# A graph layer on one core: 13 counted and 22 gathered chunks to a block, three pair buffers, another order of slots in the front

### What does this kernel compute?

```python
h = jnp.maximum(_layernorm(x, axis=-1), 0.0)
degs = segment_sum(ones, dst, N)
norm = jnp.maximum(degs, 1.0) ** (-0.5)
edge_in = jnp.concatenate([h[dst], h[src]], axis=-1)
msg = edge_in @ W.T + b
msg = (norm[src] * norm[dst])[:, None] * msg
out = x + segment_sum(msg, dst, N)
```

### Which lines change?

A block has 13 counted chunks and two groups of 11 gathered ones, 35 in all. There are 44 blocks instead of 43, 991 gathered chunks instead of 1,047, and 1,716 build products instead of 1,548; the first group still has 12 gathered chunks, and the tail group 11 instead of 3. The pair one-hots have three buffers instead of two, and VectorE may write them one further ahead. The rows of A are 136 wide instead of 128, and A's two buffers reach past the first half of the large SBUF tensor. In the front, the tables that say in which slot each step is issued are new, and GpSimd's list work is put into functions that it calls in another order.

```diff
-    SPLITS_TO = [min(max(0, u - 1), max(0, (u - SPLIT_FROM) * 13 // 10)) for u in range(NU + 1)]
+    SPLIT_AT = [8, 9, 9, 9, 10, 11, 12, 12, 14, 16, 16, 17, 18, 18, 18, 19, 19, 20, 20, 21, 22, 24, 25, 26, 26, 27, 28, 28, 28, 28]
+    SPLITS = [[e for e in range(NU + 2) if SPLIT_AT[e] == u] for u in range(NU + 1)]
-    CUT_AT = {2: 0, 8: 1, 11: 2, 14: 3}
-    HOT_AT = {3: 1, 9: 2, 12: 3}
-    COUNT_END = {1: 0, 7: 1, 10: 2, 13: 3}
-    TURN_END = {3: 0, 9: 1, 12: 2, 15: 3}
-    DEG_AT = {4: 0, 10: 1, 13: 2, 16: 3}
-    NORM_AT = {5: 0, 11: 1, 14: 2, 17: 3}
-    STATS_AT = {0: 1, 1: 2, 4: 3, 6: 4, 7: 5, 8: 6}
-    BASE_AT, CHECK_REL_AT, CHECK_AT, SUM_AT, FLAG_END = 0, 7, 14, 20, 22
+    COUNT_END = {1: 0, 6: 1, 10: 2, 17: 3}
+    CUT_AT = {3: 0, 9: 1, 13: 2, 18: 3}
+    HOT_AT = {5: 1, 9: 2, 16: 3}
+    TURN_END = {3: 0, 9: 1, 14: 2, 18: 3}
+    DEG_AT = {5: 0, 9: 1, 15: 2, 19: 3}
+    NORM_AT = {8: 0, 10: 1, 19: 2, 24: 3}
+    STATS_AT = {1: (1, 2, 3), 3: (4,), 7: (5,), 8: (6,)}
+    PARTS_AT = {8: (0, 2), 11: (2, 3), 19: (3, 4), 20: (4, 6), 25: (6, 7)}
+    BASE_AT, CHECK_REL_AT, CHECK_AT, SUM_AT, FLAG_END = 0, 1, 6, 9, 21
-    GR = 12
-    GP = 12
+    GS = (11, 11)
+    GATHERED = sum(GS)
+    FIRST = 12
+    GP = 13
-    K = NR * GR + GP
-    CS = N1 * GR
+    K = GATHERED + GP
+    CS = N1 * FIRST
+    PITCH = P + 8
...
-        return [(s + 1, q) for q in ((0, 1, 2, 3, 4, 5, 6), (7, 8, 9, 10, 11))[i]]
+        return [(s + 1, q) for q in ((0, 1, 2, 3, 4, 5, 6), (7, 8, 9, 10, 11, 12))[i]]
-        return {12: range(12), 7: (0, 1, 3, 5, 7, 8, 10), 5: (0, 2, 3, 5, 7), 0: ()}[len(BUILDS[r])]
+        return {13: (0, 0, 1, 2, 3, 4, 5, 6, 7, 8, 9, 10, 11), 7: (0, 1, 3, 4, 6, 7, 9), 6: (0, 1, 3, 4, 6, 8), 0: ()}[len(BUILDS[r])]
...
-        n, m = GR * NR, GR * i + j
-        return HI * m // n, HI * (m + 1) // n
+        n, m = GATHERED, GAT[i] + j
+        return (HI * m // n, HI * (m + 1) // n) if j < GS[i] else (0, 0)
...
-        PAIR = [in_x(HI * W14 // 2).bitcast(bf16) for _ in range(2)]
+        PAIR = [in_x(HI * W14 // 2).bitcast(bf16) for _ in range(3)]
...
-            for i in range(2):
-                means(i)
-                centred_rows(i)
-            variances(0)
             pool.wait_ge(dst_ready, 1)
             U.tensor_tensor(rel, dstT[:, :], rel, ALU.subtract).then_inc(rel_ready, 1)
+            means(0)
+            centred_rows(0)
+            means(1)
+            centred_rows(1)
+            variances(0)
             means(2)
+            list_places()
+            means(3)
+            means(4)
+            block_columns()
             centred_rows(2)
...
+            variances(1)
+            means(5)
             centred_rows(3)
+            means(6)
             variances(2)
+            variances(3)
+            block_gaps()
+            centred_rows(4)
+            centred_rows(5)
+            nodes_of_places()
             centred_rows(6)
...
-                    if m >= 2:
-                        dve.wait_ge(built, 3 * (m - 1))
-                    V.tensor_scalar(PAIR[m % 2].rearrange("p (h w) -> p h w", w=W14), IOTA[:, :, 0:W14],
+                    if m >= 3:
+                        dve.wait_ge(built, 3 * (m - 2))
+                    V.tensor_scalar(PAIR[m % 3].rearrange("p (h w) -> p h w", w=W14), IOTA[:, :, 0:W14],
...
-                                while pairs < min(B0[r] + n + 2, len(ALL_BUILDS)):
+                                while pairs < min(B0[r] + n + 3, len(ALL_BUILDS)):
...
-                        if j % 4 == 3:
-                            for jj in range(j - 3, j + 1):
-                                if jj < k:
-                                    gathered(r, jj)
+                        if j < k and (j % 4 == 3 or j == k - 1):
+                            for jj in range(j // 4 * 4, min(j + 1, k)):
+                                gathered(r, jj)
```

More of the change, by code:

```diff
@@ L64, in gnn_layer @@
     HALVES_TO = [sum(1 for h in HALVES if h[0] < u) for u in range(NU + 1)]
-    SPLIT_FROM = 6
-    SPLITS_TO = [min(max(0, u - 1), max(0, (u - SPLIT_FROM) * 13 // 10)) for u in range(NU + 1)]
-    SPLITS = [list(range(SPLITS_TO[u], SPLITS_TO[u + 1])) for u in range(NU)]
-    SPLITS.append(list(range(SPLITS_TO[NU], NU + 2)))
-    CUT_AT = {2: 0, 8: 1, 11: 2, 14: 3}
-    HOT_AT = {3: 1, 9: 2, 12: 3}
-    COUNT_END = {1: 0, 7: 1, 10: 2, 13: 3}
-    TURN_END = {3: 0, 9: 1, 12: 2, 15: 3}
-    DEG_AT = {4: 0, 10: 1, 13: 2, 16: 3}
-    NORM_AT = {5: 0, 11: 1, 14: 2, 17: 3}
-    STATS_AT = {0: 1, 1: 2, 4: 3, 6: 4, 7: 5, 8: 6}
-    BASE_AT, CHECK_REL_AT, CHECK_AT, SUM_AT, FLAG_END = 0, 7, 14, 20, 22
-    GR = 12
-    GP = 12
+    SPLIT_AT = [8, 9, 9, 9, 10, 11, 12, 12, 14, 16, 16, 17, 18, 18, 18, 19, 19, 20, 20, 21, 22, 24, 25, 26, 26, 27, 28, 28, 28, 28]
[11 more added lines that the diff above has]
+    GATHERED = sum(GS)
+    GAT = [sum(GS[:i]) for i in range(len(GS))]
+    FIRST = 12
+    GP = 13
     W14 = 14
-    NR = 2
+    NR = len(GS)
     N1 = 1
@@ L89, in gnn_layer @@
     H3ROW = 388
-    K = NR * GR + GP
-    CS = N1 * GR
+    K = GATHERED + GP
+    CS = N1 * FIRST
     S = (REAL_CH - CS) // K
     CT = CS + S * K
-    TAIL = [(c, min(GR, REAL_CH - c)) for c in range(CT, REAL_CH, GR)]
-    RG = [(GR * r, GR) for r in range(N1)]
-    RG += [(CS + K * s + GR * i, GR) for s in range(S) for i in range(NR)]
+    TAIL = [(c, min(FIRST, REAL_CH - c)) for c in range(CT, REAL_CH, FIRST)]
+    RG = [(FIRST * r, FIRST) for r in range(N1)]
+    RG += [(CS + K * s + GAT[i], GS[i]) for s in range(S) for i in range(NR)]
     RG += TAIL
-    PB = [CS + K * s + GR * NR for s in range(S)]
+    PB = [CS + K * s + GATHERED for s in range(S)]
     R0 = [sum(k for _, k in RG[:r]) for r in range(len(RG) + 1)]
@@ L101, in gnn_layer @@
     CLEAR = 100
-    LAST_OFF = P - W14
+    PITCH = P + 8
+    LAST_OFF = PITCH - W14
     FIRST_OFF = CLEAR - W14
@@ L232, in gnn_layer @@
         first_i, beyond = rel.bitcast(i32), rel[:, 0:S * GP].rearrange("p (s k) -> p s k", k=GP)
-        passed = rel[:, 0:S * (GP + 1)].rearrange("p (s k) -> p s k", k=GP + 1)
-        AW = HI * P // 2
+        passed, ahead = (rel[:, i * S * (GP + 1):(i + 1) * S * (GP + 1)].rearrange("p (s k) -> p s k", k=GP + 1) for i in range(2))
+        AW = HI * PITCH // 2
         A0_STORED = sum(1 for i in range(PASSES) if CUTS[i] * D < AW)
-        A = [EX[:, i * AW:(i + 1) * AW].bitcast(bf16).rearrange("p (h c) -> p h c", c=P) for i in range(2)]
-        carve = [0]
+        A = [XE[:, i * AW:(i + 1) * AW].bitcast(bf16).rearrange("p (h c) -> p h c", c=PITCH) for i in range(2)]
+        carve = [2 * AW - XW]
         def in_x(words):
@@ L248, in gnn_layer @@
         G = in_x(SLOTS * H3ROW // 2).bitcast(bf16).rearrange("p (j r) -> p j r", r=H3ROW)
-        OH = [in_x(GR * P // 2).bitcast(bf16).rearrange("p (j n) -> p j n", n=P) for _ in range(2)]
+        OH = [in_x(FIRST * P // 2).bitcast(bf16).rearrange("p (j n) -> p j n", n=P) for _ in range(2)]
         OHL = [in_x(GP * P // 2).bitcast(bf16).rearrange("p (j n) -> p j n", n=P) for _ in range(2)]
-        PAIR = [in_x(HI * W14 // 2).bitcast(bf16) for _ in range(2)]
+        PAIR = [in_x(HI * W14 // 2).bitcast(bf16) for _ in range(3)]
         IOTA = in_x(HI * 16 // 2).bitcast(f16).rearrange("p (h w) -> p h w", w=16)
@@ L256, in gnn_layer @@
         t1 = in_x(D)
-        x_st = [in_x(D) for _ in range(3)]
+        x_st = [sb(f"x_st{i}", [P, D], f32) for i in range(3)]
         z_st = [in_x(D) for _ in range(3)]
@@ L279, in gnn_layer @@
         a_first_i = sb("a_first_i", [P, 2], i32)
-        limits = sb("limits", [P, 4], f32)
-        outside = sb("outside", [P, 9], f32)
+        limits = sb("limits", [P, 5], f32)
+        outside = sb("outside", [P, 10], f32)
         flag = sb("flag", [1, 2], f32)
@@ L289, in gnn_layer @@
         ones = sb("ones", [1, P], f32)
-        zero_row = sb("zero_row", [1, P], f32)
+        zero_row = last_row[0:1, :]
         gcar = [0]
@@ L610, in variances, with list_places @@
                 U.tensor_tensor(var[:, s], var[:, s], dif[:, s], ALU.add).then_inc(var_ready, 1)
-            for i in range(2):
-                means(i)
-                centred_rows(i)
-            variances(0)
+            places = in_steps(rel2)[:, :, GATHERED:K]
+            bases = in_steps(base)[:, :, GATHERED:K]
+            def list_places():
+                pool.wait_ge(base_ready, 1)
+                U.tensor_tensor(rel2[:, 0:CS].rearrange("p (r k) -> p r k", k=FIRST), dstT[:, 0:CS].rearrange("p (r k) -> p r k", k=FIRST),
+                                base[:, 0:CS:FIRST].unsqueeze(2).broadcast_to([P, N1, FIRST]), ALU.subtract)
+                for i in range(NR):
+                    U.tensor_tensor(in_steps(rel2)[:, :, GAT[i]:GAT[i] + GS[i]], in_steps(dstT)[:, :, GAT[i]:GAT[i] + GS[i]],
+                                    in_steps(base)[:, :, GAT[i]:GAT[i] + 1].broadcast_to([P, S, GS[i]]), ALU.subtract)
+                for c0, k in TAIL:
```

(101 more changed lines are left out.)

### What did one profiled run look like?

The page is one execution under the profiler, slowest core; times in us unless marked ns, Lnnn a source line. Parts: engine busy times, 40 slices in busy tenths (PEclk is TensorE's granted clock), DMA queues, the critical chain, the costliest instruction groups (busy, mean ns, idle before and its releaser), DMA issues.

```text
span 1522.4 us, 27755 instructions
## 1 busy us (share of the span) xinstructions
PE 1377.6 (90%) x8258; PEld 816.9 (54%) x8258; DVE 915.4 (60%) x1957; ACT 858.6 (56%) x1726; POOL 1117.4 (73%) x1181
## 2 busy tenths in 40 slices
PE   6676499999999999999999999999999999999997
PEld 4555155555555555555555555555555555555554
DVE  8987755655556565656565655555565556565643
ACT  4448555555566555655665566555665556556550
POOL 5773477777777777777777777777777777777775
PEclk9869799999999999999999999999999999999999
DMA  8116733333333333333333333333333333333332
GB/s 216 48 59 180 188 85 94 93 94 89 100 90 93 90 94 94 92 92 93 95 94 93 90 99 88 95 90 98 90 93 89 95 93 94 95 92 97 89 95 77
DMA packets 119510, 149.42 MB, mean 98 GB/s; under 512 B 21964, under 2 KB 101516, under 8 KB 119166
## 3 DMA queue, kind: packets, MB, share of 16 engines
q0 software_dynamic: 50256, 104.06, 27.1%
q1 hardware_dynamic: 69104, 43.57, 10.5%
HBM read 124.99 MB, written 22.56 MB: 97 GB/s over the span
## 4 chain that ended last, share of the span: by engine, by line
PE 74%; DVE 13%; ACT 5%; issue 3%; POOL 3%; ACTq 1%; DMA 1%; POOLq 0%; DVEq 0%; SPq 0%
PE bank L1428 39%; PE bank L1419 18%; PE bank L1408 11%; PE bank L1439 5%; DVE XE L1183 3%; ACT XE L843 2%; POOL XE L682 2%; DVE XE L1178 2%; DVE HB L932 2%; DVE XE L1163 2%; DVE XE L1177 1%; DVE XE L1179 1%; ACTq L838 1%; DVE HB L921 1%; ACT XE L740 1%
## 5 line engine op out<-in xcount | busy, mean ns | idle before, releaser
L682 POOL DMA_INDIRECT XE<-table,srci x1047 | 1024.9, 979 | 359.4 <-issue 293.9
L843 ACT CAST XE<-bank 128x462 f32 (+1 forms) x1548 | 767.4, 581 | 553.3 <-PE bank L1419 552.9
L1428 PE MATMUL bank<-HB,XE 128*128 128x387 bf16 x4214 | 805.5, 327 | 1.2 <-ACT XE L843 1.2
L1428 PEld LDWEIGHTS bank<-HB,XE 128*128 128x128 bf16 x4214 | 409.1, 97 | 293.4 <-ACT XE L843 1.4
L1419 PE MATMUL bank<-XE 128*128 128x462 bf16 (+1 forms) x1548 | 401.3, 358 | 73.6 <-DVE XE L1163 67.2
L1163 DVE TENSOR_SCALAR XE<-XE,rel 128x1372 bf16<-128x1372 f16 x516 | 303.9, 603 | 247.3 <-PE bank L1419 245.7
L1419 PEld LDWEIGHTS bank<-XE 128*128 128x128 bf16 x1548 | 147.0, 97 | 236.3 <-DVE XE L1163 75.3
L1408 PE MATMUL bank<-XE 128*128 128x387 bf16 x1047 | 217.4, 328 | 3.9 <-DMA XE<-table,srci 3.9
L1177 DVE COPY XE<-bank 128x129 f32<-128x129 f32 x131 | 37.9, 289 | 294.3 <-PE bank L1408 287.4
L1148 DVE TENSOR_TENSOR XE<-bank,rel 128x1536 bf16<-128x1536 f32 x88 | 152.7, 1735 | 0.0
L1408 PEld LDWEIGHTS bank<-XE 128*128 128x128 bf16 x1047 | 101.3, 97 | 77.8 <-DMA XE<-table,srci 6.6
(11 more groups left out here) (155 smaller groups left out, 463.2 us busy)
## 6 DMA issues: line engine op xcount, KB each, us to landing
XE<-table,srci POOLq DMA_INDIRECT x1047, 2.7
XE<-in_x SPq DMA_DIRECT2D x97, 64.0 KB
XE<-own_rows SPq DMA_DIRECT2D x97, 64.0 KB
out_nodes<-XE SPq DMA_DIRECT2D x97, 64.0 KB, 1.7
table<-HB SPq DMA_DIRECT2D x4, 1358.0 KB, 13.2
XE<-in_x SPq DMA_DIRECT2D x6, 896.0 KB, 11.0
own_rows<-XE SPq DMA_DIRECT2D x5, 896.0 KB, 3.8
table<-HB SPq DMA_DIRECT2D x6, 388.0 KB, 7.4
```

Of the source, the lines that this page charges most:

```text
L682: pool.indirect_dma_start(G[:, n % SLOTS, :], None, table3[:, :], bass.IndirectOffsetOnAxis(ap=srci[:, c0 + j:c0 + j + 1], axis=0)).then_i ...
L843: A_.copy(A[s % 2][:, h0:h1, bass.ds(column, W14)], BUILD[i][:, 0:(h1 - h0) * W14].rearrange("p (h w) -> p h w", w=W14)).then_inc(counts_m ...
L1428: last = T.matmul(DENSE[s % 2][:, 0:3 * (D + 1)], A[s % 2][:, h, :], H3[:, h, 0:3 * (D + 1)], start=(h == 0), stop=(h == HI - 1), skip_gro ...
```

### How fast was the old version?

| what | before |
|---|---|
| profiled execution | 1524.35 us, span 1522.4 us |
| TensorE busy | 1377.6 us (90%) |
| GpSimd busy | 1117.4 us (73%) |
| VectorE busy | 915.4 us (60%) |
| ScalarE busy | 858.6 us (56%) |
| TensorE busy, 0 to 100 / 100 to 200 us | 65.27 / 63.91 us |
| TensorE busy, 400 to 700 us | 284.68 us |
| granted clock, 0 to 100 / 100 to 200 / 400 to 700 us | 0.83 / 0.81 / 1.00 |
| TensorE's waits for gathered rows, 1500 to 1516 us | 0.89, 0.62, 0.89, 0.32, 0.90, 0.31 us |

### Did it help?

Run time stayed within half a per cent, up by 0.21%.

The kernel takes 1526.94 us, the median of 12 runs (1525.67 to 1528.4), against 1523.01 us for the kernel before (12 runs): a ratio of 1.0021, 95% interval [1.0012, 1.0029]. It is slower by 0.2%. The profiled execution's span is 1525.5 us, against 1522.4.

The account below looks back on a forecast made before the run. TensorE was taken to set the block loop's pace, with GpSimd close behind before the change. Loop -10, end -3 and front -2 us summed to about -15, shaded to -13: 1512 us, 1496 to 1530 in 8 cases of 10.

Parts of the forecast that it names:

- ScalarE's wait of 0.6 us a block: In the block loop, TensorE waits 0.6 us a block for ScalarE's copies, at five pairs of builds in neighbouring slots.
- A block of 29.9 us, 10 us less over the loop: TensorE's block: 29.3 us of products plus 0.6 of waits; 43 blocks at 29.9 against 42 at 30.84 give -10 us.
- The pair wait goes with a third buffer: In the block loop, TensorE's 1.43 us wait for a pair one-hot that VectorE writes late disappears, two one-hots standing ready.
- GpSimd close behind TensorE, at 30.0 us a block, and no limit after the change: GpSimd's 24 gathers take 30.0 us a block before; 22 at 1.25 take 27.5 us after and no longer limit.
- The end, 3 us shorter: After the loop, most of 4 us of waits for gathers goes and six products add 1.0 us: -3 us.
- The front, 2 us shorter, a guess: Before the first block, an order with earlier range checks gains 2 us, net of a 13th build.
- The 13th build ahead of the first block: In the front, one more build before the first block adds 1.5 us.
- The strongest way to slower: In the block loop, the pair wait only moves slot: 31.0 us a block, about 1560 us; any slowdown over 0.2%: 0.19.

### Why was the prediction wrong?

It forecast 1512 us, faster; the time was 1526.94, inside the range given (1496 to 1530) and on the other side of the time before. The main cause of the measured outcome: TensorE waits 1.2 us a block for ScalarE to copy out the builds' banks, where it waited 0.4 before. Together with the 13th build (0.6 us) this gives back nearly all of the 1.6 us a block that the third pair buffer took away. A block of 35 chunks therefore takes 30.35 us instead of 30.75 for 36, which is 0.867 us a chunk instead of 0.854, and there is one block more. Only the earlier start of the first block, by 12.3 us, brings the total back to within 4 us. That the time stayed inside the range is luck: the front gained 10 us more than the guess for it, and without that the sum would be about 1537.

- **ScalarE's wait of 0.6 us a block: the failed step.** The prediction saw that five pairs of builds stand in neighbouring slots and put 0.6 us on the waits there. It was 1.2: builds took 8.8 us a block and their products alone 7.6. A single row of before already held the price, a build of 1.07 us instead of 0.74, and the prediction took about a third of five times that. Its count was off too, the other way: four of the pairs have only four or five dense products between, and cost 0.34, 0.20, 0.43 and 0.25 us; the fifth has four gathered products there as well and cost nothing. With only the slots spread, so that one pair without gathered products between is left, the builds took 7.8 us and the kernel 1498.32, 28.6 us less than after the change, a ratio of 0.9846 [0.9829, 0.9862] to the kernel before.
- **A block of 29.9 us, 10 us less over the loop.** The products' sum (16.2 + 3.6 + 7.7 + 1.8 = 29.3) was right to 0.1. The period was 30.35, so 43 blocks cost 19 us more than forecast. A smaller error came from the block before, taken as 30.84 from one block where the mean is 30.75: 42 x 0.09 = 4 us. Together the loop is 13.5 us longer, not 10 shorter.
- **The pair wait goes with a third buffer.** Right: no wait for a pair is left among the waits of the steady stretch (270 to 1450 us), and with two buffers put back the kernel took 1581.16 us and the wait of 1.51 us was there again.
- **GpSimd close behind TensorE, at 30.0 us a block, and no limit after the change.** The second half was right: in the kernel after GpSimd waits for free slots (105.9 us in the steady stretch). The first was too low, since it took the shortest gather for all of them. Gathers started every 1.284 us on average, 30.8 us for 24, so GpSimd as well as TensorE filled the whole block before. With the third buffer alone the kernel therefore did not gain but took 1539.06 us, with TensorE waiting for gathered rows. The 13th counted chunk and the third buffer need each other: 30.75 us a block with neither, 30.99 with the buffer alone, 31.63 (for 35 chunks) with the chunk alone, 30.35 (for 35) with both.
- **The end, 3 us shorter.** It became 1.9 us longer. Eleven gathered chunks now follow the last block instead of three. GpSimd, which had been held at a full ring of buffers, pauses for the last time at 1482.44 us and then issues 27 gathers back to back. TensorE waits for each of the last five, 0.7 to 1.0 us apiece. GpSimd's timeline in the kernel after:

```profile
...
1476.59 1.09 POOL L700 DMA_INDIRECT XE<-table,srci  x1 [3.73 <-PE bank L1426]
...
1482.44 0.95 POOL L700 DMA_INDIRECT XE<-table,srci  x1 [0.98 <-PE bank L1426]
...
1515.33 0.95 POOL L700 DMA_INDIRECT XE<-table,srci  x1 [0.30 <-issue]
```

- **The front, 2 us shorter, a guess.** It was 12.3 us shorter. With the new order of the front alone, in the kernel with the old blocks, the first gather started 14.3 us earlier and the kernel took 1513.63 us, 8.8 less, a ratio of 0.9942 [0.9926, 0.9959]. The 13th build ahead of the first block, put at 1.5 us, shows in no row: from the first gather to the first dense product it took 21.4 us with 12 builds (the new front with the old blocks) and with 13 (after the change).
- **The strongest way to slower, a pair wait that only moves to another slot, was the wrong one.** That wait did not come back; what ate the gain was the wait for copies, which the prediction had seen and priced too low.

TensorE's busy share rose from 90 to 94% while the time rose too. The Trainium skill, on its page "Perfetto Trace Analysis" (Identifying the Most-Contended Engine), says that matmul busy time is a poor measure of the distance to the engine's limit, as matmuls are pipelined, and that the weight loads' busy time is a better one. This trace agrees: from 270 to 1450 us the waits for copies show as 93.7 us of idle weight loads and as 1.5 us of idle products, and the weight loads' busy share went from 54 to 55%. The idle time says where the waits are and not what they cost, which is 1.2 us a block, 47 us in that stretch.

### What carries over to other kernels?

Where two productions write the same single-buffered PSUM banks (the memory that TensorE writes its products to), leave at least the consumer's copy time between their starts: here ScalarE needs about 1.5 us for a build's three banks. Builds 1.24 us apart paid 0.34 and 0.43 us, builds 1.41 us apart 0.20 and 0.25, and one 1.90 us apart nothing. Price such a wait from the row that already shows it, times the number of places, and price an engine's cadence from its mean and not from its shortest instruction. When two engines fill a stage equally, relieving either one alone gains nothing, so test the parts of a change in pairs.

### What did the runs show of the hardware?

A gather's issuing instruction on GpSimd takes 0.95 us, and in the steady stretch longer only beside VectorE's write of a pair one-hot (a 128x1372 comparison from f16 to bf16). From 300 to 1440 us of the kernel before, the 371 gathers that ran beside none took 0.949 us on average and never over 0.96; of the 518 that overlapped one, the mean was 1.000 and 60 were over 1.1. In the kernel before with a third pair buffer the mean was 1.030 and 112 of 513 were over 1.1, and that makes the mean cadence 1.299 instead of 1.284 us. From the first gather to the last it took 1357.2 us instead of 1342.8, and its span is 12.9 us longer although its first gather starts 1.8 us earlier, so this is its whole loss.

What counts is when the one-hot starts. Take the gathers of the kernel before that overlapped a single one. When it started 0.05 to 0.25 us ahead of the gather, all 28 were over 1.1 us, at a mean of 1.25. When it started between 0.05 us ahead of the gather and 0.25 us after it, none of 97 was, at a mean of 0.948. With the third pair buffer the bad start came 62 times instead of 28, and 59 of these gathers were over 1.1 us.

One such place, GpSimd's timeline of that kernel:

```profile
...
735.04 1.29 POOL L682 DMA_INDIRECT XE<-table,srci  x1 [0.30 <-issue]
736.64 0.95 POOL L682 DMA_INDIRECT XE<-table,srci  x1 [0.30 <-PE bank L1408]
...
```

And VectorE's:

```profile
...
734.95 1.06 DVE L1163 TENSOR_SCALAR XE<-XE,rel 128x1372 bf16<-128x1372 f16 x2
...
```

The Trainium skill, on its page "SBUF — State Buffer" (SBUF: two separate sides), says that some VectorE instructions hold a port pair that GpSimd needs for writing a transfer's descriptors, and that GpSimd is blocked until they end. The direction agrees, with 1.29 instead of 0.95 us at 735.04, where the one-hot had started 0.09 us earlier; the mean cost of an overlap, 0.05 us in the kernel before, is far below the one-hot's own 0.6 us, and most overlaps cost nothing. A third buffer does not by itself bring the costly ones: the kernel after has it too, with 58 of 558 overlapped gathers over 1.1 us, and with its slots spread there are 127 of 545. Why the bad start becomes more frequent in one order than in another was not tried.
